# A state-space and attention tower: state sums by accumulating transposes, a float32 last feed-forward product, twelve products with C on GpSimd, and a new order

## The chip, the core and the metric

The kernel runs on one core of one Trainium2 chip. The metric is the device time of one execution in microseconds (us), lower is better. TensorE (PE) makes the matrix products, VectorE (DVE), ScalarE (ACT) and GpSimd (POOL) the elementwise work, SyncE (SP) issues most DMAs. Each engine runs its own list of instructions in order; semaphores tie the lists together.

## The reference, cut to what matters

64 sequences of 125 tokens with 256 features pass an attention layer with its feed-forward (`_L0_tok_ref`), then a selective state-space layer, then a feed-forward with ternary weights, both with a residual:

```python
x_dbl = u @ W_x                                   # -> dt (16), B (16), C (16)
delta = softplus(dt @ W_dt + b_dt)                # 512 channels
deltaA = exp(einsum('bld,dn->bldn', delta, A)); deltaB_u = einsum('bld,bln->bldn', delta * u, B)
h = deltaA[t] * h + deltaB_u[t]                   # a scan over the tokens, 16 states a channel
y[t] = einsum('bdn,bn->bd', h, C[t])              # the sum over the 16 states
h2 = h1 + ((y + u * D_param) * silu(res)) @ W_out
g = gelu(ternary_linear(layernorm(h2), w_up))
out = h2 + ternary_linear(g, w_down)              # each divides its input by the root of its mean square
```

## The kernel before, in words

The 64 sequences go in 16 groups of four (T = 500 tokens). 18 steps run one after another; the step of group n works on three groups at once: `pre` of the next group (attention, its feed-forward f1 and f2, layer norm, `w_in`, convolution, `w_x`, `w_dt`, up to delta and du), `scan` of this group, and `post` of the group before (`z`, `w_out`, layer norm, `up`, gelu, `down`, store). Step 0 has `pre` alone, step 1 has no `post`, steps 2 to 15 (fourteen) have all three, step 16 has no `pre`, step 17 only `post`.

**Scan.** 32 units a step (two halves of 256 channels, 16 states each). A unit j is: `term` (L561, POOL: du times a row of B into one of six `work` slots), `decays` (L649, ACT: two Exp into PSUM, two slots), `state` (L1011, DVE: the scan), a product with a row of C, in `read` (L1020, DVE) or for the j in POOL_READS in `readp` (L573, POOL, eight of 32), and `sum_` (L827, PE): the slot goes as moving operand through the identity into `y_acc`, two PSUM banks that add up 16 units. `term` j waits until `sum_` j-6 has freed its slot. `skip` (L1030) adds u times D to unit 0 and 16. When 16 units are in, `zh` (L1039) or, in the next step, `z` (L1045) multiplies y by the gate into `gated`, the input of `w_out` (L840).

**Feed-forward of post.** `up` (L866) makes eight tiles of 128 x 500 in PSUM. `gelu_` computes each twice, into float16 (L681) and into float32 (L682); `low_gelu` (L1105, DVE) writes the difference of the two as a second float16 part, and `down` (L886) multiplies both parts with the float16 ternary weights. `square_` (L689) and POOL's `square_sum` (L602) make the mean square.

**Order.** PE_PLAN, ACT_PLAN, DVE_PLAN and POOL_PLAN are the lists of one step, written out by hand: `name*3` is the next three pieces of that name. All tiles of PE but `y_acc` share two PSUM banks (`ring`), in the order of PE_PLAN. SP issues the rows of B and C for each unit (L527, L532); at the end of a step it waits for the store of `post` (L693, the last entry of ACT_PLAN) and only then goes on to the rows of the next step. ScalarE loads a function table (ACT_TABLE_LOAD) wherever the function changes between exp, log, gelu and silu.

## Time and profile before

| | us |
|---|---|
| median of 3 runs | 2733.8 (2722.69 to 2739.51) |
| the profiled execution | 2733.35 |
| its span, first to last instruction | 2731.6 |
| TensorE's mean granted clock, of full speed | 0.915 |
| busy: PE / DVE / ACT / POOL | 2462.6 / 2217.7 / 1795.0 / 1746.1 |
| chain that ended last: PE / ACT / DVE / waiting at issue / POOL | 66% / 12% / 9% / 8% / 3% |

Busy time counts an engine's instructions as the profiler recorded them; instructions of PE overlap at their ends, so the pitch from one start to the next tells what a product costs. A float32 product is two instructions in the records, a float16 product or a float32 transpose one.

### The profile page before, as it was taken

The page shows a single profiled execution, that of the slowest core. Times are in us where ns is not written, and L with a number is a line of the kernel's source. Part 1 is how long each engine was busy: PE and PEld are TensorE (multiplying, and loading weights), DVE is VectorE, ACT ScalarE, POOL GpSimd, SP SyncE. Part 2 cuts the span into 40 slices and gives each one's busy share as a digit, 9 for nine tenths or more (in the row PEclk, how much of TensorE's full clock was granted, in tenths as well). Part 3 has the DMA queues.
Part 4 walks back from the last instruction along what each step waited for, and adds up shares of the span by engine and source line. Part 5 has one row for each costly group of instructions (what it writes and reads, how often), then busy time and mean ns, then how long its engine had stood idle before and what let it go on. Part 6 is the DMA issues. An engine that isn't in the chain of part 4 may idle for free.

```text
span 2731.6 us, 28053 instructions
## 1 busy us (share of the span) xinstructions
PE 2462.6 (90%) x8396; PEld 1344.6 (49%) x8396; DVE 2217.7 (81%) x2187; ACT 1795.0 (66%) x3275; POOL 1746.1 (64%) x852
## 2 busy tenths in 40 slices
PE   5879899999989999998999999998999989889665
PEld 3435454554645445554544555454545545445233
DVE  4169797987979798897979889797988979798793
ACT  1364775867668586766769676676867677676552
POOL 0067575766858576775757577585857768476682
PEclk7879899998989999998999999899998989899887
DMA  3045253434535343453534354353435435343450
GB/s 127 0 112 131 80 125 88 126 77 124 123 84 122 94 129 77 135 115 88 125 88 127 76 140 110 95 119 99 121 74 135 109 98 124 94 109 77 125 123 15
DMA packets 160425, 282.80 MB, mean 104 GB/s; under 512 B 18113, under 2 KB 159105, under 8 KB 159506
## 3 DMA queue, kind: packets, MB, share of 16 engines
q1 hardware_dynamic: 151426, 271.78, 39.2%
q10 hardware_dynamic: 8848, 9.22, 1.1%
q8 instruction: 69, 1.13, 0.2%
q14 instruction: 82, 0.67, 0.1%
HBM read 271.71 MB, written 9.22 MB: 103 GB/s over the span
## 4 chain that ended last, share of the span: by engine, by line
PE 66%; ACT 12%; DVE 9%; issue 8%; POOL 3%; DVEq 0%; DMA 0%; ACTq 0%; POOLq 0%
PE y_acc L827 26%; PE ring L958 8%; PE ring L948 8%; PE ring L886 4%; DVE decay L1011 4%; PE ring L968 4%; PE ring L866 4%; ACT decay L649 3%; PE ring L840 3%; ACT region_pre L702 2%; PE ring L983 2%; PE ring L896 2%; PE ring L976 2%; ACT region_pre L711 2%; DVE work L1020 2%
## 5 line engine op out<-in xcount | busy, mean ns | idle before, releaser
L561 POOL TENSOR_TENSOR work<-du,b_rows 128x1000 f32<-128x1000 f32 x512 | 1191.6, 2351 | 113.5 <-PE y_acc L827 70.3
L827 PE MATMUL y_acc<-work,ident 128*128 128x500 f32 x2048 | 997.9, 624 | 41.6 <-POOL work L573 22.2
L1011 DVE TENSOR_TENSOR_SCAN decay<-decay,work 128x1000 f32<-128x1000 f32 x384 | 855.2, 2234 | 62.1 <-ACT decay L649 38.8
L649 ACT ACTIVATE decay<-delta,neg_a 128x500 f32<-128x500 f32 x1024 | 648.1, 673 | 277.0 <-DVE work L1020 240.7
L827 PEld LDWEIGHTS y_acc<-work,ident 128*128 128x128 f32 x2048 | 397.4, 202 | 481.5 <-issue 406.7
L573 POOL TENSOR_TENSOR work<-work,c_rows 128x1000 f32<-128x1000 f32 x128 | 295.8, 2311 | 289.7 <-DVE work L1011 289.6
L1020 DVE TENSOR_TENSOR work<-decay,c_rows 128x1000 f32<-128x1000 f32 x384 | 455.9, 1194 | 6.2
L1011 DVE TENSOR_TENSOR_SCAN work<-decay,work 128x1000 f32<-128x1000 f32 x128 | 286.1, 2235 | 34.2 <-ACT decay L649 34.0
L968 PE MATMUL ring<-region_pre,w_in 128*128 128x500 f32 x512 | 239.0, 613 | 31.9 <-ACT gate L754 31.2
L702 ACT ACTIVATE region_pre<-ring,neg_max 125x125 f32<-125x125 f32 x256 | 89.4, 365 | 245.0 <-DVE neg_max L1145 244.9
L948 PE MATMUL ring<-h,w_f 128*128 128x500 f32 x512 | 227.8, 589 | 1.4 <-ACT h L726 0.7
L958 PE MATMUL ring<-w_f,region_pre 128*125 128x256 f32 x1024 | 226.1, 379 | 0.8 <-ACT region_pre L732 0.8
L958 PEld LDWEIGHTS ring<-w_f,region_pre 128*125 128x125 f32 x1024 | 192.1, 188 | 37.9 <-issue 4.2
L614 POOL TENSOR_TENSOR delta<-region_mlp 128x1000 f32<-128x1000 f32 x16 | 36.8, 2298 | 251.2 <-ACT region_mlp L796 251.2
L602 POOL TENSOR_TENSOR sumsq<-sumsq,region_post 128x500 f32<-128x500 f32 x112 | 140.5, 1254 | 77.9 <-ACT region_post L689 77.0
L968 PEld LDWEIGHTS ring<-region_pre,w_in 128*128 128x128 f32 x512 | 100.3, 199 | 163.2 <-issue 105.1
L948 PEld LDWEIGHTS ring<-h,w_f 128*128 128x128 f32 x512 | 96.1, 191 | 125.2 <-issue 101.1
L840 PE MATMUL ring<-w_out,gated 128*125 128x256 f32 x512 | 144.7, 446 | 3.2 <-DVE gated L1045 2.7
L866 PE MATMUL ring<-region_post,w_up 128*128 128x500 f16 x512 | 130.6, 384 | 18.6 <-ACT gelu L682 12.6
L840 PEld LDWEIGHTS ring<-w_out,gated 128*125 128x125 f32 x512 | 112.0, 224 | 50.0 <-DVE gated L1045 13.6
L886 PE MATMUL ring<-w_down,region_mlp 128*125 128x256 f16 x1024 | 119.2, 279 | 6.5 <-DVE region_mlp L1105 6.5
L886 PEld LDWEIGHTS ring<-w_down,region_mlp 128*125 128x125 f16 x1024 | 117.3, 141 | 14.4 <-DVE region_mlp L1105 7.3
(147 smaller groups left out, 2834.3 us busy)
## 6 DMA issues: line engine op xcount, KB each, us to landing
b_rows<-bc_scratch SPq DMA_DIRECT2D x512, 250.0 KB, 3.6
c_rows<-bc_scratch SPq DMA_DIRECT2D x512, 250.0 KB, 4.1
out<-h ACTq DMA_DIRECT2D x16, 500.0 KB
region_mlp<-in_f_nat SPq DMA_DIRECT2D x1, 1024.0 KB
work<-in_up SPq DMA_DIRECT2D x1, 1024.0 KB, 9.0
work<-in_down SPq DMA_DIRECT2D x1, 1024.0 KB, 11.0
region_pre<-in_f_t SPq DMA_DIRECT2D x1, 1024.0 KB, 11.9
w_f<-in_f SPq DMA_DIRECT2D x1, 1024.0 KB, 13.1
```

Source lines behind the costliest of these rows:

```text
L561: nc.gpsimd.tensor_tensor(work[:, f % W_SLOTS], du[:, HT * h:HT * h + HT, :], b_rows[:, f % B_SLOTS].unsqueeze(1).to_broadcast([P, HT, T]) ...
L573: nc.gpsimd.tensor_tensor(w, w, c_rows[:, f % C_SLOTS].unsqueeze(1).to_broadcast([P, HT, T]), ALU.mult).then_inc(s_read_pool, 1)
L649: ins_ = nc.scalar.activation(decay[:, f % DA_SLOTS, m * T:(m + 1) * T], delta[:, HT * h + m], ACT.Exp, scale=neg_a[:, HT * h + m, n:n + 1])
L827: ins_ = nc.tensor.matmul(y_acc[m][:, 0:T], ident[:, :], work[:, (past[s_term] + j) % W_SLOTS, m], start=(j % NS == 0), stop=last, skip_gr ...
L840: mm = nc.tensor.matmul(bank(nth, "w_out", i // 2)[0:S, (i % 2) * D:(i % 2 + 1) * D], gated[:, k, i * S:(i + 1) * S], w_out[:, k, :], star ...
L866: mm = nc.tensor.matmul(bank(nth, "up", m)[:, 0:T], w_up[:, k, m * P:(m + 1) * P], xn_parts[:, part, k], start=(k == 0 and part == 0), sto ...
L886: mm = nc.tensor.matmul(bank(nth, "down", i // 2)[0:S, (i % 2) * D:(i % 2 + 1) * D], g_parts[:, part, m, i * S:(i + 1) * S], w_down[:, m, ...
L948: mm = nc.tensor.matmul(bank(nth, "f1", m)[:, 0:T], w_f1[:, k, m * P:(m + 1) * P], attn_t[:, o, k], start=(k == 0), stop=(k == KD - 1))
L958: mm = nc.tensor.matmul(bank(nth, "f2", i // 2)[0:S, (i % 2) * D:(i % 2 + 1) * D], relu[:, m, i * S:(i + 1) * S], w_f2[:, m, :], start=(m ...
L968: mm = nc.tensor.matmul(bank(nth, "w_in", m)[:, 0:T], w_in[:, k, m * P:(m + 1) * P], xn_t[:, k], start=(k == 0), stop=(k == KD - 1))
L1011: nc.vector.tensor_tensor_scan(w if j in POOL_READS else a, a, w, 0.0, ALU.mult, ALU.add).then_inc(s_state, 1)
L1020: nc.vector.tensor_tensor(work[:, f % W_SLOTS], decay[:, f % DA_SLOTS].rearrange("p (m t) -> p m t", m=HT), c_rows[:, f % C_SLOTS].unsquee ...
```

## The change

- **sum_**: the slot becomes the stationary operand and the identity the moving one, in transpose mode, one instruction for each of four sequences and two channel tiles; they accumulate, so `y_acc` holds y with tokens on the partitions (125 x 512).
- **yh, yz** (new): ACT copies the two `y_acc` banks to `y_rows` (twice a step), PE transposes them back into `ring`, and `zh` and `z` read them there.
- **down**: one float32 product in place of two float16 ones; `w_down` is float32; one gelu a tile, no `low_gelu`.
- **POOL_READS**: 12 of 32 in place of 8, so DVE's `read` goes from 24 to 20.
- **Tables**: before an exp or a log one set that holds both is loaded by hand, if it is not the last one loaded.
- **Order**: all four plans are rewritten.

```diff
-POOL_READS = [3, 6, 9, 12, 19, 22, 25, 28]
+POOL_READS = [1, 4, 7, 9, 12, 14, 17, 20, 23, 25, 28, 30]
 PE_PLAN = """
+    v qk*4 v yz*2 score w_out score w_out turn_p w_out score w_out score sum*2 turn_p sum*2 turn_post pv turn_p
+    sum turn_p turn_post pv sum up sum up*2 f1 sum*2 f1*4 up sum f1 sum*2 up*2 sum f1*2 up sum f2*2 sum*2 up
+    f2*2 sum sumsq down*2 sum down*2 sum*3 yh sum*2 yh sum*2 turn_pre*2 w_in*4 sum w_in*2 sum w_in*2 w_x sum
+    w_dt*2 sum*2 w_dt*2 sum*2
 ACT_PLAN = """
...
+    decay*2 square gelu square yh decay yh decay*6 norm_pre turn_pre*2 decay*2 w_in*3 decay w_in decay gate silu
+    gate silu*2 gate silu gate decay w_x decay keep abs*2 soft_exp soft_log abs*2 soft_exp soft_log store
 DVE_PLAN = """
+    v qk*4 v z*2 maxima state invert read maxima skip w_out state*2 invert read w_out maxima moments_post maxima
+    state shift_post invert*2 read state*2 low_post state read*2 low_post state*2 read state*2 read state read
+    state*2 read state*2 read state read f2 state skip state read state f2 read state*2 mean_sq state rms_inv
+    read*2 down state moments_pre down state shift_pre read zh*2 state*3 read*2 conv*4 state*2 read state*2 read
+    delta du
 POOL_PLAN = """
...
+    term*2 readp term square_sum*2 term square_sum term square_sum term readp term rms term readp*2 term
+    root_pre term*3 readp term*3 readp term readp delta du
...
+                        def yh(m):
+                            act.wait_ge(s_sum, past[s_sum] + NS)
+                            if post:
+                                wait_tile(act, nth, "yz", m)
+                            nc.scalar.activation(y_rows[:, m], y_acc[m][0:S, :], ACT.Copy).then_inc(s_yh, 1)
...
-                            nc.scalar.activation(g_parts[:, 0, m], src, ACT.Gelu)
-                            nc.scalar.activation(gelu[:, m % 2], src, ACT.Gelu).then_inc(s_tile_act, 1)
+                            nc.scalar.activation(g[:, m], bank(nth, "up", m)[:, 0:T], ACT.Gelu).then_inc(s_tile_act, 1)
...
                             for m in range(HT):
-                                ins_ = nc.tensor.matmul(y_acc[m][:, 0:T], ident[:, :],
-                                                        work[:, (past[s_term] + j) % W_SLOTS, m], start=(j % NS == 0),
-                                                        stop=last, skip_group_check=True)
+                                for b in range(NB):
+                                    ins_ = nc.tensor.matmul(y_acc[m][0:S, b * P:(b + 1) * P], w[:, m, b * S:(b + 1) * S],
+                                                            ident[:, :], start=(j % NS == 0 and b == 0),
+                                                            stop=(j % NS == NS - 1), is_transpose=True,
+                                                            skip_group_check=True)
...
+                        def turn_y(name, m):
+                            wait_bank(pe, nth, name, m)
+                            for b in range(NB):
+                                mm = nc.tensor.transpose(bank(nth, name, m)[:, b * S:(b + 1) * S],
+                                                         y_rows[:, m, b * P:(b + 1) * P], ident[0:S, 0:S])
...
-                                for part in range(2):
-                                    mm = nc.tensor.matmul(bank(nth, "down", i // 2)[0:S, (i % 2) * D:(i % 2 + 1) * D],
-                                                          g_parts[:, part, m, i * S:(i + 1) * S], w_down[:, m, :],
+                                mm = nc.tensor.matmul(bank(nth, "down", i // 2)[0:S, (i % 2) * D:(i % 2 + 1) * D],
+                                                      g[:, m, i * S:(i + 1) * S], w_down[:, m, :], start=(m == 0),
```

## Rows read from the trace of the kernel before

**Rows 1.** Page, part 1: busy us (share of the span) xinstructions, each engine
```profile
PE 2462.6 (90%) x8396; PEld 1344.6 (49%) x8396; DVE 2217.7 (81%) x2187; ACT 1795.0 (66%) x3275; POOL 1746.1 (64%) x852
```
**Rows 2.** Busy time by stretch (columns: stretch, length, each engine's busy us, PEclk, DMA)
```profile
150.30:297.10 146.80, 128.19 (x363) 64.60 (x364) 127.47 (x101) 87.00 (x167) 97.51 (x44) 0.87 0.43 113
1300.19:1457.88 157.69, 148.34 (x521) 81.23 (x521) 135.56 (x135) 112.44 (x206) 109.20 (x54) 0.95 0.44 109
2529.50:2674.50 145.00, 96.15 (x282) 47.60 (x280) 124.47 (x98) 72.76 (x108) 108.36 (x52) 0.86 0.48 121
2674.50:2731.60 57.10, 30.68 (x145) 22.27 (x144) 18.36 (x34) 16.90 (x31) 12.35 (x9) 0.77 0.03 9
```
**Rows 3.** DVE in order of time: start us, us, line, op [idle before <-releaser]
```profile
297.08 1.20 DVE L1188 TENSOR_TENSOR du<-delta,u 128x1000 f32<-128x1000 f32 x1
...
1367.88 0.38 DVE L1094 SCALAR_TENSOR_TENSOR shift<-mean_var,norm 125x4 f32<-125x4 f32 x1
...
1410.59 1.20 DVE L1188 TENSOR_TENSOR du<-delta,u 128x1000 f32<-128x1000 f32 x1
...
1426.44 4.37 DVE L1011 TENSOR_TENSOR_SCAN decay<-decay,work 128x1000 f32<-128x1000 f32 x2
...
2529.49 1.20 DVE L1188 TENSOR_TENSOR du<-delta,u 128x1000 f32<-128x1000 f32 x1
```
**Rows 4.** PE in order of time, same columns
```profile
1300.19 1.85 PE L866 MATMUL ring<-region_post,w_up 128*128 128x500 f16 x8 [0.27 <-DVE region_post L1100]
...
1344.46 7.07 PE L958 MATMUL ring<-w_f,region_pre 128*125 128x256 f32 x32
...
1355.59 7.15 PE L886 MATMUL ring<-w_down,region_mlp 128*125 128x256 f16 x64
1362.58 10.22 PE L827 MATMUL y_acc<-work,ident 128*128 128x500 f32 x24
1372.64 1.02 PE L849 MATMUL ring<-ident,region_pre 125*128 125x125 f32 x8
1373.50 1.84 PE L827 MATMUL y_acc<-work,ident 128*128 128x500 f32 x4
...
1390.74 5.29 PE L968 MATMUL ring<-region_pre,w_in 128*128 128x500 f32 x8 [1.99 <-ACT gate L754]
```
**Rows 5.** DVE by line, stretch 1300.19 to 1457.88: busy, mean ns | idle before
```profile
L1011 DVE TENSOR_TENSOR_SCAN decay<-decay,work 128x1000 f32<-128x1000 f32 x25 | 55.7, 2234 | 3.9 <-ACT decay L649 3.7
L1020 DVE TENSOR_TENSOR work<-decay,c_rows 128x1000 f32<-128x1000 f32 x24 | 28.5, 1194 | 0.4
L1105 DVE TENSOR_TENSOR region_mlp<-gelu,region_mlp 128x500 f16<-128x500 f32 x8 | 5.7, 737 | 0.0
```
**Rows 6.** POOL and ACT by line, the same stretch
```profile
L573 POOL TENSOR_TENSOR work<-work,c_rows 128x1000 f32<-128x1000 f32 x9 | 20.7, 2305 | 21.6 <-DVE work L1011 21.6
L682 ACT ACTIVATE gelu<-ring 128x500 f32<-128x500 f32 x8 | 4.7, 588 | 0.0
L719 ACT ACTIVATE region_pre<-ring 125x500 f32<-125x500 f32 x4 | 2.4, 588 | 2.1 <-PE ring L926 2.1
L796 ACT ACT_TABLE_LOAD x2 | 2.6, 1283 | 0.0
```
**Rows 7.** POOL's, ACT's and SP's lists in order of time, late in the step and at its border
```profile
1377.25 5.04 POOL L561 TENSOR_TENSOR work<-du,b_rows 128x1000 f32<-128x1000 f32 x2
...
1413.15 0.29 ACTq L693 DMA_DIRECT2D out<-h  x1
...
1419.79 0.32 SPq L527 DMA_DIRECT2D b_rows<-bc_scratch  x1
...
1423.48 11.38 POOL L561 TENSOR_TENSOR work<-du,b_rows 128x1000 f32<-128x1000 f32 x5 [3.02 <-DMA b_rows<-bc_scratch]
```
**Rows 8.** Line 1172, whole span: duration ns min/median/max
```profile
L1172 DVE SCALAR_TENSOR_TENSOR u<-region_mlp,w_conv,u x64: 739/740/2707, 124.6 to 2509.8; 128x500 f32<-128x500 f32 x64
```
**Rows 9.** Busy time by stretch, columns as in Rows 2
```profile
1392.00:1394.00 2.00, 2.00 (x4) 0.69 (x3) 2.00 (x2) 0.60 (x2) 0.17 (x1) 0.50 0.00 0
```

More of the change, by code:

```diff
@@ L51 @@
-    shift_post state maxima state invert read invert state low_post read state low_post state read state read
-    low_gelu*2 state*3 read*2 low_gelu state*2 read state low_gelu read state read state read state skip
-    low_gelu*2 f2 state read zh*2 read state*2 low_gelu f2 low_gelu mean_sq read state read state*2 moments_pre
-    rms_inv down read down shift_pre state read state*2 conv read state read conv*3 state*2 read state read
-    state read delta du
+    v qk*4 v z*2 maxima state invert read maxima skip w_out state*2 invert read w_out maxima moments_post maxima
@@ L60 @@
-    readp term*2 delta du
-"""
-SCAN_STAGES = {"skip", "sum", "decay", "state", "read", "readp", "add", "term", "zh"}
-POST_STAGES = {"z", "w_out", "turn_post", "up", "sumsq", "down", "high", "gelu", "square", "store", "moments_post",
-               "shift_post", "norm_post", "low_post", "low_gelu", "mean_sq", "rms_inv", "root_post", "square_sum",
+    term*4 readp term*2 root_post term readp term*4 readp term*2 readp square_sum*2 term*2 readp term square_sum
+    term*2 readp term square_sum*2 term square_sum term square_sum term readp term rms term readp*2 term
@@ L66 @@
+    root_pre term*3 readp term*3 readp term readp delta du
+"""
+SCAN_STAGES = {"skip", "sum", "decay", "state", "read", "readp", "term", "yh", "zh"}
+POST_STAGES = {"yz", "z", "w_out", "turn_post", "up", "sumsq", "down", "high", "gelu", "square", "store", "moments_post",
+               "shift_post", "norm_post", "low_post", "mean_sq", "rms_inv", "root_post", "square_sum",
                "rms"}
-FREED_BY = dict(w_out="w_out", turn_post="low_post", up="gelu", sumsq="mean_sq", down="down", qk="qk", v="v",
+FREED_BY = dict(yh="zh", yz="z", w_out="w_out", turn_post="low_post", up="gelu", sumsq="mean_sq", down="down", qk="qk", v="v",
@@ L243, in build @@
         s_high = sem("s_high")
-        s_low = sem("s_low")
         s_square = sem("s_square")
```

122 lines of the change are left out of this document (56 added, 66 removed).

## The prediction, made before the result was known

> **What bounds the kernel now.** I read the page's busy row first: PE is busy for 90% of the span, DVE for 81%, ACT and POOL for two thirds [rows 1]. A share over the whole span hides that a step has parts with different limits, so the second view is the busy time by stretch, over one full step cut from the first `up` to the next: 157.7 us, of which PE is busy 148.3, DVE 135.6, ACT 112.4, POOL 109.2, at a granted clock of 0.95 [rows 2]. The reader should see two tight engines, not one. The mean full step is a little longer: from the end of step 1 to the end of step 15 (the two outer `du`) there are 2232.4 us for fourteen steps, 159.5 each [rows 3]. Steps 1 and 16, which lack `post` or `pre`, still take 146.8 and 145.0, with PE busy only 128.2 and 96.2 [rows 2]: relief on PE alone does not bring a step much below 145 in the old order.
>
> The lists in order of time cut the step into three parts. **A**, from `du` to the first `up`: 1410.6 to 1457.9, 47.3 us. **B**, from there to `shift_pre`, the vector work that lets w_in's input be made: 1300.2 to 1367.9, 67.7 us. **C**, from `shift_pre` to the next `du`: 1367.9 to 1410.6, 42.7 us [rows 2 to 4]. In B, PE's rows follow each other without a gap (f2, the sums, `down`), and a run of six sums stands between `down` and the transposes that C needs [rows 4]. In C, PE and DVE wait on ACT in turn. In A, no unit of the new step starts until the store has landed: issued at 1413.15, SP goes on at 1419.79, the first `term` starts at 1423.48, the first `state` at 1426.44 [rows 3, 7].
>
> **The change part by part, for one full step.**
>
> *Sums.* Six sums take 1362.58 to 1372.64, so 1.68 us each; eight transposes that exist already take 1372.64 to 1373.50, so 107.5 ns each with 125 moving columns [rows 4]. A new sum is eight transposes with 128 columns: 0.86 x 128/125 = 0.88 us. I take this price, since a transpose here is one instruction and a float32 product two. No row shows a transpose that accumulates; its bound from above is a product of two instructions, 2 x 107.5 ns, which makes a sum 1.7 us and the gain nothing. Gain: 32 x 0.80 = 25.6 us of PE.
>
> *Turning y back.* 16 transposes more, 1.7 us of PE, and four copies of 125 x 512 by ACT at 0.59 [rows 6], 2.4 us. In steps 2 to 16 they lie beside other work (the units in flight for `yh`, the 13 us wait for the store for `yz`). In the last step nothing hides `yz`: about 2 us.
>
> *down.* Float16 now: 64 instructions, 7.15 us. Float32: as many and as wide products as half of it, each two instructions, which is f2's shape twice, 2 x 7.07 = 14.1 us [rows 4]. Loss 7.0 us of PE, in B, on the path. PE's sum: 25.6 - 1.7 - 7.0 = 16.9 us less, 148.3 to 131.4.
>
> *One gelu, no low_gelu.* ACT saves 8 x 0.588 = 4.7 us, DVE 5.7 us [rows 5, 6].
>
> *Four reads to POOL.* DVE saves 4 x 1.194 = 4.8, POOL pays 4 x 2.305 = 9.2 [rows 5, 6]. DVE comes to 135.6 - 5.7 - 4.8 = 125.1, POOL to 118.4. POOL's cover is its idle time, 48.5 us of the step; if it were late, the sums and the freeing of slots would be late next.
>
> *Tables.* The order before changes the function 14 times a step, the new one 10 times (counted in the two plans); the four that go lie in the exp and log run of C. 4 x 1.283 = 5.1 us of ACT [rows 6]; three of them stand between the first exp and the store, so the store is issued about 3.9 us earlier. If the load by hand came on top of the automatic one, five exp switches would cost 1.283 each, 6.4 us, in place of the gain; ACT would still be at 113 of 146.
>
> *New order, part A.* `state` 0 to 6 and five reads stay ahead of the first `up`, so A's length after the first `state` stays. Ahead of it the store's chain stays too (the store is still the last entry). `du` itself comes 1.3 us (one load) and about 1.2 (one tile of abs and relu, now after the first log) earlier, the store 3.9; relative to `du` that is 1.4 less. A: 47.3 to about 46.
>
> *Part B.* PE's list from the first `up` to the end of `down`: 8 up at 0.86 = 6.9, 8 f1 of a sum's old shape 13.4, f2 14.1, down 14.1, 12 sums at 0.88 = 10.6; together 59.1 [rows 4]. DVE then needs half of its `down`, one scan and `shift_pre`, 3.5 us: 62.6. DVE's own list over the same part: 18 scans at 2.234 = 40.2, 10 reads = 11.9 [rows 5], and about 7.5 of small pieces (my estimate, out of the 27.8 us that are neither scan, read nor low_gelu in its 135.6): 59.6. So PE and DVE run level. B is 62.6 plus 2 for hand-overs: 64.5.
>
> *Part C.* DVE: 7 scans 15.6, 5 reads 6.0, conv 4 x 2 x 0.74 = 5.9 [rows 8], zh 1.3, delta and du 2.4: 31.2. PE needs 13 sums 11.4, transposes 1.7, w_in, w_x and w_dt (products of a sum's old shape, 8 + 2 + 2 times 1.68) 20.2: 33.3 at the full clock. Before, the six sums after `down` held the transposes back and ACT's four loads stood in the tail; both go. C: 34, down from 42.7.
>
> **The sum.** 46 + 64.5 + 34 = 144.5 in place of 157.7: 13.2 us a step, 185 for fourteen. Outside: step 0 saves its loads, 3.9; step 1 four reads and the loads, 8.6; step 16 DVE's 10.5 less what POOL takes back, say 5 (its POOL is busy 108.4 of 145.0 [rows 2]); the last step gains 8 x 0.588 and pays 7.0 for `down` and 2 for `yz`, more because its clock stands at 0.77 [rows 2], say 6 worse. Together 12 less. 2731.6 - 185 - 12 = 2535; the profiled execution lies 1.8 us above its span and 0.5 below the median, so the time is 2536.
>
> **Where the rows leave doubt.** *The clock.* After an idle gap of 1.99 us ahead of w_in, PE's stretch runs at 0.50 of the clock, its 1.2 GHz level, and comes back [rows 4, 9]. In step 16, with PE busy 96 of 145 us, mostly in sums with gaps, the mean is still 0.86 [rows 2]. I therefore keep the full clock in B and a mean near 0.9. The Trainium skill, "TensorE: Matmul & The Clock Gate", Part 4, says that the full level does not come on for products in transpose mode. By that rule a stretch that holds little but the new sums would sink to half; no row here has transposes alone for long enough to show it, and it is the second rival. *The shared port.* A conv instruction took 0.74 us in the median and 2.71 at most [rows 8]; the longest began at 1380.1, inside two of POOL's terms from 1377.25 to 1382.3 [rows 7]. The Trainium skill, "SBUF — State Buffer", on who shares a port, says that a DVE instruction with two SBUF inputs and a GpSimd instruction that reads SBUF shut each other out for a whole instruction. The trace agrees, 2.71 beside 0.74.
>
> **Rivals.**
>
> *1. The hand-overs eat half.* Four engines now have 131, 125, 118 and about 105 us in a step of 145; before, only two were above 115. POOL does 12 reads in the middle of its terms, in an order fixed by hand, and a unit waits for both. Take four more of C's eight conv pieces hit by POOL, 4 x 1.97 = 7.9 us [rows 8]: 152.4 a step, 2536 + 14 x 7.9 = 2647. For it: POOL's readp waited 21.6 us in a step for DVE's scans already [rows 6]. Against: low_gelu, another piece with two SBUF inputs, goes.
>
> *2. The clock falls in C (slower than before).* C holds seven sums that now come at DVE's pace, then w_in. C's PE work is 33.3 us at the full clock, 66.6 at half. The step loses its whole gain when C grows from 34 to 47, so when over 40% of that work runs at half. At 60%: 53.3 us, 163.8 a step, 2536 + 14 x 19.3 = 2806. For it: the drop in rows 9 stands in just this part. Against: 0.86 in step 16 with more idle time.
>
> *3. An accumulating transpose costs two instructions.* Then a sum stays at 1.7, PE has 8.7 + 148.3 = 157 us of work and bounds again: about 167 a step, 2731.6 + 14 x 9 = 2858. It decides from about 180 ns a transpose. Against: nothing in the traced transposes points to a second pass.
>
> *4. B reaches DVE's own length.* If PE runs ahead and `down` is never late: B 59.6, C 32, a step of 137.6, 7 less each, 2536 - 14 x 6.9 = 2439.
>
> **Chances.** Forecast 0.58 (its own range 2470 to 2600, from 2 to 5 us a step either way), rival 1 0.20, rival 2 0.08, rival 3 0.04, rival 4 0.10. The range reaches from rival 4 to just past rival 1, 2430 to 2660, and leaves out rivals 2 and 3 and the ends of 1 and 4. About 1% is what a measurement of this kernel can tell from no change. Faster by more than that: forecast, rivals 1 and 4, 0.88; within it: half of rival 2, 0.04; slower: the rest, 0.08.
>
> **What would show it.** Right: sums at 0.88 us a run, `down` at 14 us at the full clock, steps of 144 to 147 between the `du` rows, ten table loads a step, PE near 131 of them. Wrong: two instructions per transpose in the records, a granted clock under 0.85 in C, conv at 2.7 us as a rule, or DVE idle after w_in for want of POOL's terms.

## The result, and the profile after

The median is 2638.8 us (2632.6 to 2641.7) beside 2733.0 for the kernel before on the same chip: a ratio of 0.966, 95% interval [0.962, 0.969]. The change gains 94 us, a little under half of the 197 that were forecast. The time lies in the range, and nearer to the 2647 of the first rival than to the forecast of 2536. The profiled execution takes 2637.5 us, its span 2635.7.

Page of after, part 1 (busy us, share of the span, instructions) and the shares of part 4, the chain that ended last:

```profile
PE 2274.1 (86%) x10700; PEld 1616.8 (61%) x10700; DVE 2121.3 (80%) x1995; ACT 1688.1 (64%) x3148; POOL 1893.4 (72%) x916
...
PE 36%; DVE 21%; issue 15%; ACT 13%; POOL 13%; DVEq 0%; POOLq 0%; DMA 0%; ACTq 0%
```

Against [rows 1] PE lost 188 us, DVE 96, and POOL gained 147. The chain, two thirds PE before, now passes through all four engines. That is the first sign: a step is no longer held by one engine's list.

One full step of after by stretch: from `du` to the first scan, to the first `up` (both A), to `shift_pre` (B), and on to just past the next `du` (C). Columns as in [rows 2]:

```profile
1204.84:1219.36 14.52, 14.48 (x43) 8.98 (x42) 7.40 (x11) 6.79 (x17) 7.10 (x5) 0.63 0.43 123
1219.36:1253.47 34.11, 25.33 (x155) 20.65 (x155) 33.30 (x39) 23.67 (x67) 26.61 (x12) 0.86 0.53 132
1253.47:1321.96 68.49, 65.61 (x351) 50.54 (x349) 59.31 (x49) 47.22 (x71) 63.19 (x33) 1.00 0.50 123
1321.96:1357.40 35.44, 32.88 (x132) 17.99 (x132) 33.81 (x29) 30.69 (x49) 21.51 (x10) 1.00 0.28 69
```

The second row is A after the first scan: DVE is busy 33.30 of 34.11 us. The third is B: PE 65.61 and POOL 63.19 of 68.49. The fourth has DVE at 33.81 of 35.44. A different engine is full in each stretch, and in B two.

The table below is the measuring rod for all that follows: mean times in us after the start of `du` on DVE, over the fourteen full steps, each read from the starts and ends in the lists in order of time. The forecast's row is worked out from its terms (B's list of 59.1 up to the end of `down`, the last 14.1 of it `down`).

| kernel | first scan | first up (A) | down starts | down ends | shift_pre (A + B) | next du |
|---|---|---|---|---|---|---|
| before | 17.7 | 49.4 | 105.5 | 112.6 | 117.7 | 159.5 |
| forecast | 14.4 | 46 | 91 | 105.1 | 110.5 | 144.5 |
| after | 14.4 | 50.3 | 98.3 | 114.5 | 120.1 | 152.9 |
| plain_sums (sums not transposed) | 16.5 | 53.1 | 107.2 | 123.0 | 129.5 | 167.2 |
| half_down (PE −7) | 14.5 | 50.0 | 98.0 | 107.6 | 118.9 | 153.6 |
| gelu_identity (ACT) | 14.5 | 50.9 | 98.2 | 114.2 | 119.8 | 152.5 |
| pool_short (POOL −8.8) | 14.4 | 50.3 | 98.5 | 114.5 | 120.0 | 152.8 |
| dve_short (DVE −8.8) | 14.4 | 50.2 | 98.3 | 114.3 | 119.9 | 152.0 |
| both_short | 14.4 | 50.4 | 98.5 | 114.4 | 120.0 | 152.0 |
| three_cut (PE, POOL, DVE) | 14.5 | 50.5 | 98.7 | 107.9 | 117.4 | 150.9 |
| no_square_sum (POOL −8.4) | 14.5 | 50.3 | 96.6 | 111.6 | 117.2 | 149.9 |
| skip_psum | 14.5 | 47.6 | 98.1 | 115.2 | 120.8 | 153.6 |
| skip_fixed | 14.6 | 47.4 | 98.2 | 115.2 | 120.8 | 153.5 |
| store_early | 12.9 | 47.9 | 95.8 | 111.8 | 117.4 | 150.1 |
| store_f2 | 12.0 | 46.5 | 92.9 | 107.8 | 115.7 | 150.2 |
| squares4 | 11.8 | 46.1 | 98.8 | 115.8 | 121.4 | 154.3 |
| reads8 (POOL 8 products, DVE 24) | 14.6 | 50.3 | 98.8 | 115.3 | 120.8 | 156.8 |
| reads8_store_skip | 13.3 | 47.5 | 98.6 | 115.4 | 121.0 | 157.0 |
| order | 14.6 | 52.0 | 98.3 | 113.2 | 117.7 | 156.5 |
| together | 12.3 | 46.0 | 94.7 | 112.2 | 113.9 | 152.6 |
| before_transposes | 15.7 | 46.9 | 100.7 | 108.9 | 114.4 | 155.8 |

A step became 6.6 us shorter, 92 in fourteen; the steps outside gave about 4 (95.9 of span less 92). Against the forecast, A is 4.3 too long, B 5.3, C (32.8 for 34) 1.2 too short.

**A.** DVE's list in order of time, and POOL's beside it:

```profile
1219.36 2.25 DVE L1028 TENSOR_TENSOR_SCAN decay<-decay,work 128x1000 f32<-128x1000 f32 x1 [1.82 <-POOL work L556]
...
1223.34 3.66 DVE L1047 SCALAR_TENSOR_TENSOR work<-u,d_col,work 128x500 f32<-128x500 f32 x2
...
1239.45 1.35 DVE L1092 SCALAR_TENSOR_TENSOR denom<-root 125x4 f32<-125x4 f32 x1
```
```profile
1216.96 9.50 POOL L556 TENSOR_TENSOR work<-du,b_rows 128x1000 f32<-128x1000 f32 x4 [4.21 <-DMA b_rows<-bc_scratch]
...
1238.50 2.29 POOL L556 TENSOR_TENSOR work<-du,b_rows 128x1000 f32<-128x1000 f32 x1
```

The two skip pieces (1223.34 to 1227.0) now fall into POOL's first four terms (1216.96 to 1226.46), and `denom` into another term. Each of these instructions has two SBUF inputs. By line, before and after (busy us, mean ns):

```profile
L1030 DVE SCALAR_TENSOR_TENSOR work<-u,d_col,work 128x500 f32<-128x500 f32 x64 | 48.5, 799 | 0.0
L1076 DVE SCALAR_TENSOR_TENSOR denom<-root 125x4 f32<-125x4 f32 x16 | 3.0, 188 | 1.7 <-POOL root L587 1.7
```
```profile
L1047 DVE SCALAR_TENSOR_TENSOR work<-u,d_col,work 128x500 f32<-128x500 f32 x64 | 116.4, 1857 | 0.0
L1092 DVE SCALAR_TENSOR_TENSOR denom<-root 125x4 f32<-125x4 f32 x16 | 21.1, 1321 | 1.8 <-POOL root L573 1.8
```

The second pair of skip pieces lies in B, so A pays one pair, 3.66 for 1.38, and 1.1 for `denom`: 3.4 of the 4.3 us (means over the full steps: 3.73 for 1.39, and 1.36 for 0.15). In before the same had lengthened conv: its 128 instructions (L1169 and L1172) took 141.9 us, 1.11 each, where the median of [rows 8] is 0.74. The Trainium skill, "SBUF — State Buffer", "Who interferes with whom", has it as a lock held for a whole instruction, and 1857 beside 799 ns agrees; in squares4 (experiment 5) a wait went on through three instructions.

**B.** PE, then DVE, then POOL, in order of time, around `down`:

```profile
1291.21 7.07 PE L975 MATMUL ring<-w_f,region_pre 128*125 128x256 f32 x32
1298.11 1.04 PE L830 MATMUL y_acc<-ident,work 128*125 128x128 f32 x8
1298.99 0.93 PE L894 MATMUL ring<-ones,sumsq 128*125 128x1 f32 x8
1301.46 7.14 PE L904 MATMUL ring<-w_down,region_mlp 128*125 128x256 f32 x32 [1.54 <-DVE h L1168]
...
1309.31 7.07 PE L904 MATMUL ring<-w_down,region_mlp 128*125 128x256 f32 x32
1316.22 2.78 PE L830 MATMUL y_acc<-ident,work 128*125 128x128 f32 x24
```
```profile
1291.57 3.61 DVE L1047 SCALAR_TENSOR_TENSOR work<-u,d_col,work 128x500 f32<-128x500 f32 x2
...
1298.49 2.24 DVE L1028 TENSOR_TENSOR_SCAN decay<-decay,work 128x1000 f32<-128x1000 f32 x1
1300.64 0.67 DVE L1168 TENSOR_TENSOR h<-ring,b_f 125x512 f32<-125x512 f32 x1
...
1319.81 2.25 DVE L1028 TENSOR_TENSOR_SCAN decay<-decay,work 128x1000 f32<-128x1000 f32 x1 [2.29 <-POOL work L556]
1321.96 1.00 DVE L1110 SCALAR_TENSOR_TENSOR shift<-mean_var,norm 125x4 f32<-125x4 f32 x1
```
```profile
1317.40 2.30 POOL L556 TENSOR_TENSOR work<-du,b_rows 128x1000 f32<-128x1000 f32 x1 [0.70 <-PE y_acc L830]
```

`down` waits 1.54 us for a ring bank. DVE frees it with f2's second addition (1300.64), which stands behind scan 19, and that behind the stretched second skip. At the end `shift_pre` stands behind scan 24, that waits for term 24, and POOL could start it only when PE's sum after `down` had freed the slot. In one thing the step shown is not typical: it is one of three of the fourteen whose `down` takes 14.9 us; in the other eleven `down` takes 16.6 behind the same wait, at a lower granted clock (last section).

### The profile page after: what moved, and what is told of

Its sections match the earlier page's. It is cut to its first block, busy times and chain, and to the rows that moved or that the text cites. A ratio compares the mean times of both kernels' runs of the same rounds, so it can differ in the third digit from the quotient of the medians.

```text
span 2635.7 us, 32374 instructions
## 1 busy us (share of the span) xinstructions
PE 2274.1 (86%) x10700; PEld 1616.8 (61%) x10700; DVE 2121.3 (80%) x1995; ACT 1688.1 (64%) x3148; POOL 1893.4 (72%) x916
## 4 chain that ended last, share of the span: by engine, by line
PE 36%; DVE 21%; issue 15%; ACT 13%; POOL 13%; DVEq 0%; POOLq 0%; DMA 0%; ACTq 0%
PE ring L904 9%; POOL work L556 7%; PE y_acc L830 6%; PE ring L975 5%; DVE decay L1028 5%; ACT decay L643 4%; DVE work L1037 3%; DVE work L1047 3%; PE ring L859 3%; PE ring L965 2%; DVE u L1180 2%; PE ring L993 2%; PE ring L1000 2%; POOL work L568 2%; DVE work L1028 2%
## 5 line engine op out<-in xcount | busy, mean ns | idle before, releaser
L1028 DVE TENSOR_TENSOR_SCAN decay<-decay,work 128x1000 f32<-128x1000 f32 x320 | 712.1, 2232 | 82.8 <-POOL work L556 67.1
L830 PE MATMUL y_acc<-ident,work 128*125 128x128 f32 x4096 | 555.7, 287 | 149.7 <-DVE work L1037 99.0
L830 PEld LDWEIGHTS y_acc<-ident,work 128*125 128x125 f32 x4096 | 519.9, 198 | 246.4 <-DVE work L1037 107.2
L568 POOL TENSOR_TENSOR work<-work,c_rows 128x1000 f32<-128x1000 f32 x192 | 443.3, 2309 | 273.2 <-DVE work L1028 273.1
L1028 DVE TENSOR_TENSOR_SCAN work<-decay,work 128x1000 f32<-128x1000 f32 x192 | 428.5, 2232 | 112.7 <-ACT decay L643 93.6
L1037 DVE TENSOR_TENSOR work<-decay,c_rows 128x1000 f32<-128x1000 f32 x320 | 377.9, 1193 | 5.1
L904 PE MATMUL ring<-w_down,region_mlp 128*125 128x256 f32 x1024 | 249.7, 406 | 21.8 <-DVE h L1168 21.8
L985 PE MATMUL ring<-region_pre,w_in 128*128 128x500 f32 x512 | 232.2, 601 | 12.3 <-ACT region_pre L740 11.5
L904 PEld LDWEIGHTS ring<-w_down,region_mlp 128*125 128x125 f32 x1024 | 205.5, 203 | 56.4 <-issue 22.6
L859 PE MATMUL ring<-w_out,gated 128*125 128x256 f32 x512 | 177.7, 510 | 1.6 <-DVE gated L1061 1.6
L885 PE MATMUL ring<-region_post,w_up 128*128 128x500 f16 x512 | 129.8, 383 | 19.1 <-ACT region_mlp L684 17.7
L859 PEld LDWEIGHTS ring<-w_out,gated 128*125 128x125 f32 x512 | 125.5, 256 | 33.6 <-issue 4.2
L623 ACT ACT_TABLE_LOAD x77 | 98.8, 1283 | 44.5 <-DVE neg_max L1156 30.3
## 6 DMA issues: line engine op xcount, KB each, us to landing
region_pre<-in_f_t SPq DMA_DIRECT2D x1, 1024.0 KB, 11.8
```

The source lines that it names most:

```text
L568: nc.gpsimd.tensor_tensor(w, w, c_rows[:, f % C_SLOTS].unsqueeze(1).to_broadcast([P, HT, T]), ALU.mult).then_inc(s_read_pool, 1)
L830: ins_ = nc.tensor.matmul(y_acc[m][0:S, b * P:(b + 1) * P], w[:, m, b * S:(b + 1) * S], ident[:, :], start=(j % NS == 0 and b == 0), stop= ...
L859: mm = nc.tensor.matmul(bank(nth, "w_out", i // 2)[0:S, (i % 2) * D:(i % 2 + 1) * D], gated[:, k, i * S:(i + 1) * S], w_out[:, k, :], star ...
L904: mm = nc.tensor.matmul(bank(nth, "down", i // 2)[0:S, (i % 2) * D:(i % 2 + 1) * D], g[:, m, i * S:(i + 1) * S], w_down[:, m, :], start=(m ...
L985: mm = nc.tensor.matmul(bank(nth, "w_in", m)[:, 0:T], w_in[:, k, m * P:(m + 1) * P], xn_t[:, k], start=(k == 0), stop=(k == KD - 1))
L1028: nc.vector.tensor_tensor_scan(w if j in POOL_READS else a, a, w, 0.0, ALU.mult, ALU.add).then_inc(s_state, 1)
```

## The experiments

Ratios are to the kernel before, with 95% intervals; the kernels' times by stretch stand in the table above. The letters in the expectations are theories that I held in turn: P, TensorE's list sets the step; H, hand-overs and the shared port hold it; G, GpSimd's list up to `root_pre` holds A and B together; D, VectorE's list holds them; J, GpSimd and VectorE hold them in turn; K, GpSimd alone; L, TensorE alone; M, A is VectorE's list with its collisions, B two nearly equal paths. The order here is by question, not by date.

**1. What the transposes are worth.** Sums without transpose mode in the new kernel, and transposes alone in the old one.

```diff
# plain_sums (after)
-   stop=(j % NS == NS - 1), is_transpose=True,
+   stop=(j % NS == NS - 1),
# before_transposes (before): sum_ as in the change, zh and z read y_acc as it stands
```

> The changed kernel with the same sums, same operands and order, as plain float32 products in place of transposes: two instructions for each, 1.75 us a sum in place of 0.875. Prices the transpose mode alone. Rival P: PE sets nearly all, 28 us a step more: 3000 us or above. Theory H: PE has about 20 us of waiting in a step to absorb part of it, B grows by its 12 sums, 10 us, C by some 5 to 8: 2850 to 2900 us. If transposes are what lowers the clock in part A (0.78), it rises there to 0.85 or more.

> The kernel before, with the sums alone made as accumulating transposes. Leaves out turning y back (16 transposes on TensorE and four copies on ScalarE a step), so the gated rows hold y the other way round; every other instruction of the old order stands. TensorE loses 25.6 us a step. Theory M: the gain ends at the next full engine: B from 68.3 to VectorE's 65 or so, C loses the six sums ahead of the transposes, 41.7 to 37, A stays; 8 us a step, 2615 us (2590 to 2640), so the transposes alone give about as much as the whole change (2639), and the rest of it together gives nothing. If the rest of the change earns what the forecast gave it (gelu, tables, the moved reads, the order): 2680 us or more.

plain_sums: 2853.7 us, 1.046 [1.042, 1.050]. That is theory H's time. The records show 8192 instructions for 4096 sums' blocks. The clock's condition came too: A's mean granted clock rose from 0.76 to 0.86; but PE is also busier there (46.0 of 53.1 us, 40.5 of 50.3 in after), so this run doesn't tell transposes from idle time (the part on why the prediction was right or wrong has a stretch that does). before_transposes: 2675.0, 0.981 [0.977, 0.984]. So the same piece is worth 215 us in the new order and 58 in the old one, where y is not turned back. The old order's B of before_transposes says why (columns as in [rows 2]):

```profile
1281.47:1348.97 67.50, 60.67 (x342) 45.73 (x343) 65.81 (x61) 48.88 (x74) 56.99 (x29) 0.97 0.51 122
```

PE dropped to 60.67, DVE stands at 65.81 of 67.50: the relief ends at the next full engine, as the old steps without `post` or `pre` hinted. The first expectation (2615) missed, and the second (2680 or more) came within 5 us: the other parts together give some 36 us. They lie in C (41.4 here, 32.8 in after), and A and B give 5.7 a step of that back.

**2. One engine at a time.** Each leaves work out on one engine and adds none.

```diff
# half_down
-   for m in range(KF):          # down
+   for m in range(KF // 2):
# gelu_identity
-   ACT.Gelu     +   ACT.Identity
# pool_short (dve_short the same in read, j in 3 6 10 13 19 22 26 29; both_short both)
+   t = 10 if j in (7, 14, 20, 28) else T     # columns of the product with C
```

> The changed kernel with half of the last feed-forward product left out (4 of 8 channel tiles), 7 us of PE less in part B, as short as the float16 pair was. Rival P: part B shrinks by 6 to 7 us a step, 2535 to 2550 us. Theory H: DVE and ACT hold B nearly as long, 2 to 3 us a step: 2595 to 2615 us.

> The changed kernel with Identity in place of Gelu (the gelu itself is left out, its instruction and all waits stay), so that four switches of the function table away from exp and back, 8 x 1.283 = 10.3 us a step, go from part B. Theory H: DVE's waits for ACT's decays (109 us in all) fall to under 40 and part B gets 4 to 5 us shorter: about 2570 us. Rival P: part B is held by PE's list (65.6 of 68.5 us busy), the time stays within 20 us of 2639.

> Leaves out most of four of the twelve products with C on GpSimd (units 7, 14, 20, 28: 10 columns of 500 each), so the sums use what stands there. GpSimd loses 4 x 2.2 = 8.8 us a step, no other engine gains work. Theory J (first term to the next hand-over is held by GpSimd and VectorE in turn, unit by unit, as the removal of the sums of squares let 3.0 us a step come out of 8.4): 3 us a step, 2585 us (2565 to 2605). Theory K (GpSimd alone holds it): all 8.8 a step, 2500 us. Theory L (TensorE still holds A and B): no change, 2639 us.

> Leaves out most of eight of the twenty products with C on VectorE (units 3, 6, 10, 13, 19, 22, 26, 29: 10 columns of 500 each). VectorE loses 8 x 1.1 = 8.8 us a step, no other engine gains work. Theory J: as much as from GpSimd, 3 us a step, 2585 us (2560 to 2610). Theory K: no change, 2639 us. Theory L: no change, 2639 us.

> Both of the cuts of the two runs before it, 8.8 us a step off GpSimd and off VectorE. Theory J: more than the two gains added, since each alone stops at the other: 8 us a step or more, 2510 us or less. If the two engines only lie one after the other, each with its own part of the path: the two gains added, 6 us a step, 2540 us. Theory K: as with GpSimd alone, 2500 us. Theory L: no change, 2639 us.

half_down 2636.4 us (0.967 [0.962, 0.970]), gelu_identity 2629.6 (0.964 [0.959, 0.968]; it also drops the table loads around gelu), pool_short 2639.1 (0.963 [0.957, 0.970]), dve_short 2618.7 (0.955 [0.945, 0.965]), both_short 2616.7 (0.955 [0.948, 0.962]); the before of the last three stood at 2748.7 on their chip. None moves the end of B by more than 1.2 us. Theory J, that POOL and DVE hold A and B in turn, falls with both_short, K with pool_short; L (PE alone) falls with half_down, whose own two expectations both missed. What dve_short and both_short gain, 0.9 us a step, lies mostly in C (32.0 for 32.8). B of both_short:

```profile
1241.16:1309.65 68.49, 65.45 (x351) 50.54 (x349) 55.41 (x49) 46.98 (x70) 54.92 (x32) 1.00 0.46 120
```

B keeps its length of 68.49 with POOL at 54.92 and DVE at 55.41: that agrees with PE's list and its waits being as long by themselves. In half_down the end of `down` comes 7 us earlier, and `shift_pre` then stands 11.3 us behind it (5.6 in after). C is 2.0 longer there, at a mean granted clock of 0.87 in place of 1.00.

**3. All three at once.** The cuts of half_down and both_short together.

> Leaves out half of down's products on TensorE and most of eight products with C on VectorE and four on GpSimd: the cuts that alone gave B 69.0 (down) and 69.7 (the products with C), beside 69.8. Theory M, two nearly equal paths: B falls only now, to 64 to 66, A stays at 50.3, C 32 to 34, a step of 147 to 149, 2575 us (2550 to 2600). If something else holds B (ScalarE, or the hand-overs themselves): B stays above 68.5, 2610 to 2640 us.

2594.0 us, 0.945 [0.940, 0.949]. B falls to 66.9, by 2.9, where the cuts alone gave at most 0.9. That agrees with two paths of nearly one length, and the time lies in the range stated for them (2550 to 2600), but a B of 64 to 66 was expected. A third thing stands close behind: the scan ahead of `shift_pre` waits for its term again. DVE, then POOL:

```profile
1299.84 2.25 DVE L1029 TENSOR_TENSOR_SCAN decay<-decay,work 128x1000 f32<-128x1000 f32 x1 [1.54 <-POOL work L556]
1302.00 0.98 DVE L1112 SCALAR_TENSOR_TENSOR shift<-mean_var,norm 125x4 f32<-125x4 f32 x1
```
```profile
1295.20 2.29 POOL L569 TENSOR_TENSOR work<-work,c_rows 128x1000 f32<-128x1000 f32 x1 [4.88 <-DVE work L1029]
1297.45 2.29 POOL L556 TENSOR_TENSOR work<-du,b_rows 128x1000 f32<-128x1000 f32 x1
```

That term 24 stands in POOL's list behind product 23, which waited 4.88 us for scan 23. Scan 23, product 23, term 24 and scan 24 follow each other here for 9.1 us, and PE is not among them. What holds scan 23 was not taken apart further.

**4. The skip out of the collision.** Unit 0 and 16 stay in PSUM, so skip has one SBUF input less; in skip_fixed its second pair stands one scan earlier and decay 18 behind the last square.

```diff
-   work[:, f % W_SLOTS], a, ...          # read, j % NS == 0
+   a, a, ...
-   in1=y                                  # skip
+   in1=a
# skip_fixed
- ACT  decay*2 square gelu square yh decay
+ ACT  square decay gelu square decay yh decay
- DVE  read f2 state skip state
+ DVE  read f2 skip state*2
```

> The changed kernel; the product of C for unit 0 and 16 is written back to its PSUM slot and skip reads it there, so each of skip's instructions has one SBUF input in place of two. All work is kept. Theory H (hand-overs and the shared port hold the step): skip falls from 1.86 us an instruction to about 0.73, DVE gets 4.5 us a step back, in part A and B on the path: about 2570 us. Rival P (PE still sets the step, by its half clock in part A and its full list in part B): skip may get shorter, the time stays within 15 us of 2639.

> Whole work. The skip reads its second input from PSUM, as in the run that gave 2649 us; there A lost 2.7 us and B gained 3.4, since ScalarE's decay 18 stood 5.6 us for the second skip with the last squares queued behind it. Here the second skip stands one scan earlier on VectorE, and decay 18 stands behind the last square. Theory M (A is VectorE's own list after the first state, made longer by the collisions of skip and denom with GpSimd; B is two nearly equal paths, TensorE's list and the units of VectorE and GpSimd, plus gaps made by what stands ahead in a queue): A 47.6, B 69.8 again, 2.7 us a step, 2601 us (2588 to 2612). If B is held by the skip's pieces on VectorE and not by that wait: B 72 or more, 2640 us or more.

skip_psum 2648.7 us (0.971 [0.967, 0.975]), skip_fixed 2644.7 (0.963 [0.958, 0.967], before at 2742.9). The pieces take 726 ns in skip_fixed, A falls by 2.7 and 2.9, as expected; the end of B doesn't come earlier (120.8 in both, 120.1 in after). In skip_psum a wait made by the edit stood there, ACT's decay 18 behind the skip with the last squares behind it. In skip_fixed that wait is gone, and another has its place. ACT of skip_psum; then ACT, PE and the busy time by stretch of skip_fixed:

```profile
1292.01 1.28 ACT L645 ACTIVATE decay<-delta,neg_a 128x500 f32<-128x500 f32 x2 [5.60 <-DVE work L1050]
```
```profile
1442.25 0.62 ACT L693 ACTIVATE region_post<-region_mlp 128x500 f32<-128x500 f32 x1 [4.64 <-POOL sumsq L588]
```
```profile
1457.01 9.47 PE L906 MATMUL ring<-w_down,region_mlp 128*125 128x256 f32 x32 [2.18 <-DVE h L1171]
```
```profile
1452.95:1457.00 4.05, 1.88 (x16) 1.82 (x17) 4.05 (x4) 1.28 (x2) 4.05 (x2) 0.74 0.21 41
1457.00:1459.50 2.50, 2.49 (x6) 2.04 (x7) 2.50 (x2) 1.28 (x2) 0.31 (x1) 0.50 0.99 247
```

A square on ACT waits 4.64 us for POOL's sum of squares to free its buffer, the decay behind it comes late, then two scans, f2's addition, and `down`, half of which then runs at a granted 0.50, the 1.2 GHz level, and takes 9.47 in place of 7.14. POOL's list started where it did before, 12.0 us after `du`, and runs nearly without a pause: PE is earlier, POOL is not. In all fourteen steps 5.9 us pass between f2 and `down`, 3.2 in after. The numbers of the second branch came (B 73.4), not its reason: the skip itself is short. So the price of skip in A is shown; that its removal meets POOL's list in B is read from this trace, and no run tests it by itself.

**5. POOL's list itself.** store_early lets its first term start earlier, no_square_sum takes work out of its run in B, squares4 hands part of that work to PE, reads8 gives four products back to DVE.

```diff
# store_early (ACT)
- norm_pre turn_pre*2 ...   soft_exp soft_log store
+ norm_pre store turn_pre*2 ...   soft_exp soft_log
# no_square_sum
- tensor_tensor(sumsq[:, :], ...)     + tensor_tensor(sumsq[:, 0:1], ...)
# squares4 (on store_early): POOL adds 4 of 7 tiles, PE's sumsq takes the last 3 and the sum, 16 products for 4
# reads8: POOL_READS without 7, 14, 20, 28; DVE reads them behind their scans
```

> The changed kernel with the store of post issued right after norm_pre instead of at the end of ACT's list, so that SP does not wait for it at the border. The first term starts about 4.2 us earlier, right after POOL's du. Theory G: A plus B falls by 4 us a step, 2575 to 2590 us. Rival D: DVE's first scan comes 1.9 us earlier and no more is gained, 2610 to 2625 us.

> The changed kernel with POOL's seven square_sum cut from 500 columns to one (the sum of squares is left out, every wait stays): POOL has 7 x 1.2 = 8.4 us less ahead of shift_pre, DVE, ACT and PE lose nothing. Theory G: A plus B falls by 6 to 8 us, 2530 to 2560 us. If POOL is not what holds A plus B, the time stays within 20 us of 2639.

> Whole work. The store early in ScalarE's order (as in the run that gave 2591 us), and three of the seven additions of squares leave GpSimd: TensorE adds the last four tiles in its product with ones, 12 more small products a step. GpSimd loses 3 x 1.25 = 3.75 us a step, TensorE gains about 3. Theory J: at 3.0 us for 8.4 off GpSimd, 1.3 us a step, 20 us in all: 2571 us (2560 to 2585). Theory K: 3.75 a step, 2535 us. Theory L: TensorE's 3 us come on top, 2630 us.

> The changed kernel with POOL doing 8 of the 32 products with C, as before the change, and DVE 24 (units 7, 14, 20 and 28 go back); three of the four lie ahead of shift_pre. Theory G (POOL's list from the first term of a step to root_pre holds parts A and B together): POOL has 6.9 us less there and A plus B falls from 120.1 to about 114, time 2550 to 2580 us, although DVE has 4.8 us a step more. Rival D (DVE's list holds them): A plus B grows by 3.6, time 2680 to 2710 us.

store_early 2591.0 us, 0.946 [0.939, 0.954], the fastest with the whole work. no_square_sum 2590.2, 0.947 [0.941, 0.953]. squares4 2663.6, 0.973 [0.965, 0.980] (before at 2748.7). reads8 2696.3, 0.987 [0.980, 0.993]. In store_early the first term comes 7.9 us after `du` in place of 12.0, its four terms end at 1204.30, and the skip finds POOL idle:

```profile
1195.23 9.07 POOL L556 TENSOR_TENSOR work<-du,b_rows 128x1000 f32<-128x1000 f32 x4
1209.82 2.30 POOL L568 TENSOR_TENSOR work<-work,c_rows 128x1000 f32<-128x1000 f32 x1 [5.52 <-DVE work L1028]
```
```profile
1205.58 1.38 DVE L1047 SCALAR_TENSOR_TENSOR work<-u,d_col,work 128x500 f32<-128x500 f32 x2
```

The first pair of skip takes 1.38 us in all fourteen steps. A loses 2.4 us: the first scan comes 1.5 earlier, and only 0.9 of skip's 2.3 shows behind it; where the rest goes was not traced. B keeps the gain here (69.5); that this is since POOL's list moved too fits, but is not shown. The time is just outside G's range (2575 to 2590). In no_square_sum only a short piece stands between two of POOL's terms there, and the second pair of skip gets through (POOL, DVE, PE):

```profile
1271.74 2.32 POOL L556 TENSOR_TENSOR work<-du,b_rows 128x1000 f32<-128x1000 f32 x1
1274.17 0.47 POOL L588 TENSOR_TENSOR sumsq<-sumsq,region_post 128x1 f32<-128x1 f32 x1
```
```profile
1273.02 2.22 DVE L1047 SCALAR_TENSOR_TENSOR work<-u,d_col,work 128x500 f32<-128x500 f32 x2
```
```profile
1281.51 7.14 PE L904 MATMUL ring<-w_down,region_mlp 128*125 128x256 f32 x32 [0.15 <-DVE h L1168]
```

Skip falls from 3.61 to 2.22, and the wait ahead of `down` from 1.54 to 0.15: the same 1.4 us. And without that wait `down` takes 14.9 us in all fourteen steps, 16.2 in the mean of after. That makes 2.7 of the 3.0 us a step: nearly all came from the collision and the wait behind it. POOL's load taken off elsewhere gave nothing (pool_short).

squares4 was meant to unload POOL, and the step grew by 4.1 us over store_early; `down` starts 7.9 us behind f2's end in place of 3.2. Two things changed at once there (DVE, then POOL):

```profile
1295.39 8.04 DVE L1050 SCALAR_TENSOR_TENSOR work<-u,d_col,work 128x500 f32<-128x500 f32 x2
...
1308.88 0.67 DVE L1171 TENSOR_TENSOR h<-ring,b_f 125x512 f32<-125x512 f32 x1
```
```profile
1293.14 6.86 POOL L556 TENSOR_TENSOR work<-du,b_rows 128x1000 f32<-128x1000 f32 x3
1299.93 2.31 POOL L568 TENSOR_TENSOR work<-work,c_rows 128x1000 f32<-128x1000 f32 x1
```

With the sums of squares gone, three terms and a product follow each other without a break, and the second pair of skip takes 8.04 us in place of 3.63. Its first instruction alone lasts from 1295.39 to 1302.78, through three POOL instructions one after the other, until the run ends at 1302.24. f2's second addition, which frees the bank for `down`, so ends at 1309.55. The 16 products that `sumsq` now takes end at about 1310.2, hardly later. So this run doesn't price them: by these rows `down` could have started some 0.6 us earlier without them.

reads8, dearer by 57 us than after, says the four moved reads were a gain: A stays, B grows by 0.7 and C by 3.2, since DVE is what is full in C. D's time came, G's did not.

One more run combined reads8, store_early and skip_psum:

> The changed kernel with three edits together: 8 products with C on POOL, the store issued after norm_pre, skip reading unit 0 and 16 from PSUM. Theory G: POOL's list gets 11 us shorter in A plus B and DVE gets 2 us of contention back in exchange for 3.6 of reads; the forecast's lengths of PE and DVE take over, A plus B near 111, a step of 144: 2500 to 2530 us. Rival D: no faster than 2610 us.

2694.0 us, 0.985 [0.979, 0.992]: theory G's figure missed, and D's bound held. With DVE's 4.8 us back, an earlier store and a faster skip shorten A to 47.5, and B takes it back (73.5).

**6. What stands ahead in a queue.** order moves four pieces, store_f2 one of them on top of store_early, together has store_early, skip_fixed and order.

```diff
# order (store_f2: the first DVE line alone)
- DVE  skip state read state f2 read     + DVE  skip state read f2 state read
- DVE  down state shift_pre read         + DVE  down shift_pre state read
- POOL readp*2 term root_pre term*3      + POOL readp*2 root_pre term*4
- PE   yh sum*2 turn_pre*2 w_in*4 sum w_in*2 sum w_in*2 w_x
+ PE   yh sum turn_pre*2 w_in*2 sum w_in*2 sum w_in*2 sum w_in*2 w_x
```

> Whole work, order alone: VectorE's second f2 addition goes ahead of scan 19, shift_pre ahead of scan 24, GpSimd's root_pre ahead of term 24, and TensorE's turn_pre ahead of sum 24. Theory M: the gap between f2 and down falls from 3.2 us to about 1.5, the stretch from the end of down to shift_pre from 5.6 to about 1.5, B from 69.8 to 64; C grows by what was moved into it, to 35 or 36; 3 us a step, 2597 us (2580 to 2615). If these pieces only swap places and the units set the pace: C grows by all that B loses, 2639 us (2630 to 2650).

> Whole work: the store early (2591 us) and VectorE's second f2 addition ahead of scan 19, nothing else moved. If the gap between f2 and down (3.2 us a step) is on the path by itself: 1.5 us a step, 2570 us (2560 to 2580). If GpSimd, which runs without a pause from the seventh term to the end of B, sets the pace there too: no change, 2591 us (2583 to 2600).

> Whole work: the store early, the skip from PSUM with its order mended, and the order of the run before these two. Theory M: the gains add, since they lie in different places (A 45.5, B 64 to 66, C 35): 146 us a step, 2540 us (2510 to 2570). If the units of VectorE and GpSimd set the pace of the whole step: no faster than the store alone, 2585 to 2600 us.

order 2685.1 us (0.978 [0.973, 0.982]), store_f2 2592.4 (0.950 [0.946, 0.953]), together 2625.7 (0.955 [0.950, 0.961]). All three shorten B (65.7, 69.2 with an A of 46.5, and 67.9 with 46.0), and none gains over what it was built on: in order C grows from 32.8 to 38.8, more than B lost, and A by 1.7, which was not traced. In all three C's mean granted clock is 0.91 or 0.92, where after has 1.00. The moved transposes wait for a ring bank that DVE's `zh` frees, and that stands behind the scan and the read that were let through after `shift_pre`:

```profile
1340.11 2.26 DVE L1109 SCALAR_TENSOR_TENSOR shift<-mean_var,norm 125x4 f32<-125x4 f32 x1 [0.33 <-POOL norm L578]
```
```profile
1346.67 1.90 PE L867 MATMUL ring<-ident,region_pre 125*128 125x125 f32 x8 [5.01 <-DVE gated L1055]
```

In store_f2 `down` starts 2.9 us earlier, of which 1.4 come from A (the order there is the same; its granted clock ahead of the first scan is 0.74, 0.64 in store_early), and the step is the same: the wait went to `shift_pre` (7.9 us behind `down` in place of 5.6) and to C. These waits mark where a unit is late; taking one away only shows the next.

## Why the prediction was right or wrong, point by point

- **A sum costs 0.88, `down` 14.1, one instruction a transpose: right.** Three sums take 2.62 us by the pitch (B's rows of PE, 1316.22; 2.78 with the tail), the halves of `down` 7.14 and 7.07 at the full clock. The third rival is out: 4096 instructions. Its price was right: 2858 us and 167 a step, and plain_sums measured 2853.7 and 167.2.
- **The first scan at 14.4 after `du`, C at 34, ten table loads: right.** 14.4, 32.8, and 61 + 77 + 16 = 154 loads over all steps.
- **The clock: rival 2 did not come; the full clock in B was not quite kept.** C ran at a mean granted 1.00, with sums and transposes among them. By the Trainium skill's rule ("TensorE: Matmul & The Clock Gate", Part 4) stretches of them would have sunk; the trace doesn't bear it out. In step 1 PE runs nothing but transposes from 228.08 to 257.3, and within them the clock comes up to its full level (columns as in [rows 2]):

```profile
237.95:242.60 4.65, 4.56 (x20) 4.17 (x21) 4.34 (x4) 1.62 (x3) 0.00 (x0) 0.50 0.43 138
242.70:244.20 1.50, 1.50 (x14) 1.27 (x13) 1.50 (x1) 0.77 (x2) 0.00 (x0) 1.00 0.31 84
```

  "I therefore keep the full clock in B" failed by a little: B's mean is 0.98, lost in `down` (1.3 us a step, last section). In A the clock fell from 0.85 to 0.76.
- **A: the step that failed first.** "`state` 0 to 6 and five reads stay ahead of the first `up`, so A's length after the first `state` stays." The list was right, its prices were not: skip and `denom` were carried over at their old durations, and the new order puts them beside POOL's terms. 35.9 us after the first scan in place of 31.6: skip and `denom` are 3.5 of these 4.3, and skip_psum and skip_fixed take 2.7 and 3.0 of it away.
- **B: the step that failed most.** "PE and DVE run level. B is 62.6 plus 2 for hand-overs: 64.5." PE's list was right but for `sumsq`: 59.1 us forecast from the first `up` to the end of `down`; in the step shown the starts of its rows give 6.8 for `up`, 13.4 f1, 13.8 f2, 13.9 `down`, 10.5 for twelve sums and 0.8 `sumsq`, 59.2. The 2 us for hand-overs were mis-sized: that stretch lasts 62.9 (1253.47 to 1316.38), so 3.7 are waits, 1.54 of them ahead of `down`, and behind it 5.6 pass to `shift_pre` in place of 3.5. That makes 68.5; the mean of 69.8 has 1.3 more, as `down` takes 16.2 in the mean, and 14.9 here and in store_f2, where it doesn't wait.
- **POOL: "POOL's cover is its idle time, 48.5 us of the step".** By stretch, before had 17.4 us of it in A, 12.4 in B and 20.6 in C; after has 7.0 in B, so the cover was thin there. But the load as such cost nothing: pool_short takes 8.8 us off and the time stays, and reads8 says that the move gained. What cost was where POOL's instructions lie, beside skip and `denom`; in skip_fixed it was also a buffer for a square that POOL freed late.
- **Rival 1 was the one, its size by luck.** Its mechanism came, hand-overs and POOL stretching DVE's pieces with two SBUF inputs; its place did not: conv fell from 142 to 120 us, skip rose from 48.5 to 116.4 and `denom` from 3.0 to 21.1. So 2647 for 2639 was priced from conv pieces that got cheaper. My estimate from the means above: the collisions make 3.5 us a step in A and, with the wait ahead of `down` and its clock, up to 2.7 in B, 6.2 of the 9.6 that A and B are too long; that the part in B would come back by itself no run shows, since skip_fixed lost it to another wait. Rival 4 is refuted by half_down: with `down` early, B is 69, not 59.6.
- **Outside the full steps** 12 us were forecast, about 4 came: step 0 lost 3.5, step 1 6.2 (8.6 forecast), step 16 3.3 up to its last sum (5 forecast), and the last step grew from 57.1 [rows 2] to 66.4, by 9.3 (6 forecast). There `down` takes 15.98 us, 10.11 before, and `w_out` 9.46, 7.17 before.
- **Slips in the sums.** 2535 plus 1.8 and 0.5 is 2537, not 2536, and ACT with loads by hand on top comes to 111, not 113; nothing rests on either.

Adding up: 8.4 us a step too little (4.3 + 5.3 − 1.2), 118 in fourteen, and 8 outside, make 126; the forecast took its 157.7 from one step while the mean was 159.5, which gives 25 back: 101, nearly the 103 between 2536 and 2639. Shown by runs: the price of the skip's collision in A, that no one engine's list holds B, the part of the transposes. Only in part shown: that B has two paths of nearly one length (66.9 where 64 to 66 was expected). Only argued: what holds three_cut at 66.9, and why skip_fixed's B is longer.

## What to carry to other kernels

Price a moved piece by what will run beside it, not by its old duration: here a 0.69 us piece became 1.86 in the mean because its new place lies inside another engine's instructions. A step's idle time says little about the stretch where work is added; cut the step into stretches and look for the fullest two engines in each, since relief on one ended at the next within a few us here. Before reordering around a wait, try to start the chain that feeds all units earlier: here moving the store alone gave 48 us, more than any mended wait. And look at more than one step: the one shown above had the clock in `down` that only three of fourteen had.
